# Four gated cross-attention and expert layers on eight cores: transfers and weight folds reordered, the latent query projection folded ahead of the experts, the output fold behind them

## The chip, the cores and the metric

The kernel runs as one program on the 8 cores of one Trainium2 chip (cores 0 to 3 are one die, 4 to 7 the other). Each core owns 128 of the 1024 token rows (4 batches of 256), with the whole batch's context beside them; no core waits for another. The metric is the device time of the slowest core, in microseconds.

## What is computed

Four layers, each a gated attention step and a gated feed-forward step on the residual x:

```python
x = x + tanh(g_xattn[0]) * graph_attention(ctx, layernorm(x))      # top-76 of 256 scores
x = x + tanh(g_ffn[0])   * sixteen_experts_top6_plus_shared(layernorm(x))
x = x + tanh(g_xattn[1]) * latent_attention(layernorm(x), ctx)
x = x + tanh(g_ffn[1])   * ternary_mlp(layernorm(x))               # weights rounded to -1, 0, 1
x = x + tanh(g_xattn[2]) * shared_key_attention(layernorm(x), ctx)
x = x + tanh(g_ffn[2])   * lora_experts_top2(layernorm(x))
x = x + tanh(g_xattn[3]) * causal_attention(layernorm(x), ctx)
x = x + tanh(g_ffn[3])   * adapter_experts_top2(layernorm(x))
```

The latent attention is the one that the change rewrites:

```python
q_hk  = (hidden_q @ Wq.T).reshape(b, s, H, K)              # 16 heads of 128
q_big = einsum('bshk,hkq->bshq', q_hk, w_kc_q)             # 192
q_r   = einsum('bshq,hqr->bhsr', q_big, W_qr)              # 64
k_r   = einsum('bld,hdr->bhlr', kv_rope, W_kr)
attn  = softmax(q_r @ k_r)
ctx_c = attn @ kv_rope                                     # 64
out   = einsum('bhsd,hkd->bshk', ctx_c, w_kc_kv).reshape(b, s, H * K) @ Wo.T
```

Everything is float32.

## The kernel before, in words

Tokens lie on the 128 partitions. The order of the work is written out by hand: each engine has one program (`block.sync`, `gpsimd`, `scalar`, `vector`, `tensor`), and `all_fills` (L73) lists in which order the eight banks of PSUM are filled; a bank is refilled when its reader has drained it. All loads come from one queue, SyncE's.

*Early part.* VectorE takes the 76th largest of 256 scores in rounds of MAX8 and MATCH_REPLACE8 (L686 to L698). Beside it TensorE multiplies weights with weights, which needs no token ("folds"), always for four heads at once: `fold_out` (L1026, products of wkv1 and wo1T, into PM), `fold_keys` (L1016, rotated context keys, into KR), `fold_mixed` (L1036) and `fold_mix` (L1049), which multiply w_kc_q with W_qr and turn the product, into CQ. ScalarE empties each bank. Between them stand fillers, `keep_busy` (L1057): matmuls of ones with ones that nobody reads. After `fold_mixed(1)` and `fold_mix(0)` comes the graph transposition (L1099); VectorE then adds to X (L717), normalises it (`normalise`, L635, with the inverse deviation from GpSimd's `rstd`, L353 to L357), and TensorE turns XN (`turn`), runs the router (L1114) and starts the experts. Folds mixed 2 and 3 and mix 1 to 3 lie in the waits behind the graph transposition, keys 2 and 3 after the experts' first group.

*Experts.* Seven groups of up to four chunks of 128 rows: `up(g)` (L1124) and `down(g)` (L1137).

*Latent attention.* After the experts `weight_sums` (L741) add up the ternary weights' absolute values; `latent_heads` (L1245) computes q_hk for four heads at a time from XT and wq1, `latent_queries` (L1258) multiplies by CQ; then `scores` (L1198), VectorE's `maxima` (L793, L795), ScalarE's exponentials (L528), VectorE's `scale` (L813), transpositions (L1180), `latent_values` and `latent_output` (L1228). VectorE's `thresholds` (L753 to L757) and `signs` (L747, L748) stand ahead of the first maxima, and so does `mean_remover` (L661). GpSimd's own `signs` (L385 to L387, four pieces) run beside. Behind them GpSimd has `rstd(3)` for the ternary layer's normalisation and then `head_keys` (L394, two operations of 128x2048), which spreads the keys of the shared attention over the heads and is needed at L1207.

*Ternary layer and the rest.* L1308 is its first product; then the shared attention, the lora experts, the causal attention and the adapter experts.

## Time and profile before

| | us |
|---|---|
| median of 3 runs | 193.07 |
| lowest and highest | 191.47, 193.68 |
| profiled execution: span of its slowest core (core 4) | 191.7 |
| spans of the eight cores | 186.3 to 191.7 |
| what lies around the span, taken as median less span | 1.4 |

The profile is of one execution on each core; all answers below are of core 4 unless they say otherwise. Busy shares on core 4: TensorE 87%, VectorE 52%, ScalarE 33%, GpSimd 28%. Times run from the first instruction of the span. In a timeline row stand start, length, engine, line, operation, output<-input, sizes, count, and in brackets the idle time ahead of it with what ended it. A float32 matmul shows as two MATMUL instructions, so "x6" behind a filler line is three fillers.

### The profile page before, as it was taken

The numbers are of one execution on the slowest core, as the hardware profiler recorded it, in microseconds if no ns is written. First come the engines' busy times: TensorE is split into PE (matmuls) and PEld (weight loads), VectorE is DVE, ScalarE is ACT, GpSimd is POOL, SyncE is SP. The second block draws the span as 40 slices with busy tenths as digits, with TensorE's granted clock in tenths as the row PEclk, the third lists the DMA queues.
The fourth block names the chain that finished last, engine by engine and source line by source line (L and its number), as shares of the span: only waits on it lengthen the run. The fifth ranks groups of instructions, "written<-read, shape, count | busy, mean of one in ns | idle before, by whom it ended". The sixth has DMA issues, their size and how long they took to land.

```text
span 191.7 us, 3108 instructions; the slowest of 8 cores (186.3 to 191.7 us)
## 1 busy us (share of the span) xinstructions
PE 166.6 (87%) x1168; PEld 128.7 (67%) x1168; DVE 99.6 (52%) x252; ACT 62.4 (33%) x178; POOL 53.0 (28%) x63
## 2 busy tenths in 40 slices
PE   7666899999999999659958779479989999999983
PEld 5322558887999999459836557379845777657682
DVE  0499920233444336913986972711359744388451
ACT  2132212253111112302265772101049802199110
POOL 3120000011000000102999992880011951120010
PEclk9999999999999999988996999956999999999998
DMA  4999999999999999994000000000000000000000
GB/s 60 233 241 232 240 229 281 313 298 294 284 297 259 254 266 206 333 292 173 1 2 3 0 2 0 0 3 0 0 2 0 3 0 0 3 2 0 3 0 29
DMA packets 15423, 23.20 MB, mean 121 GB/s; under 512 B 1528, under 2 KB 9840, under 8 KB 15408
## 3 DMA queue, kind: packets, MB, share of 16 engines
q1 hardware_dynamic: 15408, 23.00, 44.1%
q8 instruction: 9, 0.15, 0.3%
q14 instruction: 6, 0.05, 0.1%
HBM read 22.87 MB, written 0.13 MB: 120 GB/s over the span
## 4 chain that ended last, share of the span: by engine, by line
PE 61%; DVE 13%; ACT 8%; issue 7%; DMA 6%; SPq 4%; POOL 1%; DVEq 0%; ACTq 0%; POOLq 0%
PE PS L1124 12%; ACT W_g L528 6%; PE PS L1137 6%; DMA arena<-in_wo1T 6%; PE PS L1061 5%; PE PS L1308 4%; PE PS L1207 4%; PE PS L1180 4%; PE PS L1023 3%; PE PS L1245 3%; PE PS L1382 2%; DVE XN L635 2%; PE PS L1044 2%; PE PS L1372 2%; DVE W_g L813 2%
## 5 line engine op out<-in xcount | busy, mean ns | idle before, releaser
L528 ACT ACTIVATE W_g<-PS,NM,RS 128x256 f32<-128x256 f32 x48 | 26.3, 580 | 9.8 <-DVE NM L795 5.1
L356 POOL TENSOR_TENSOR RS<-MV,eps 128x1 f32<-128x1 f32 x8 | 1.8, 222 | 92.4 <-DVE MV L627 92.4
L1061 PE MATMUL PS<-ones 128*128 128x128 f32 x100 | 19.1, 336 | 1.1 <-DVE absum L655 1.1
L1061 PEld LDWEIGHTS PS<-ones 128*128 128x128 f32 x100 | 16.7, 240 | 4.0 <-issue 2.7
L1180 PEld LDWEIGHTS PS<-ident,W_g 128*128 128x128 f32 x96 | 11.2, 145 | 7.5 <-issue 7.2
L1180 PE MATMUL PS<-ident,W_g 128*128 128x128 f32 x96 | 13.3, 285 | 3.4 <-DVE W_g L813 3.3
L801 DVE TENSOR_REDUCE NM<-PS 128x2 f32<-128x512 f32 x16 | 11.0, 689 | 6.6 <-PE PS L1207 6.5
L764 DVE SCALAR_TENSOR_TENSOR gated<-early,PS 128x512 f32<-128x512 f32 (+2 forms) x7 | 4.4, 630 | 16.4 <-ACT early L499 16.4
L1245 PE MATMUL PS<-XT,arena 128*128 128x128 f32 x64 | 9.5, 314 | 3.9 <-issue 3.9
L1124 PE MATMUL PS<-XT,W_g 128*128 128x128 f32 x100 | 12.5, 277 | 0.0
L1124 PEld LDWEIGHTS PS<-XT,W_g 128*128 128x128 f32 x100 | 12.1, 192 | 0.4
L1124 PE MATMUL PS<-XT,W_u 128*128 128x128 f32 x100 | 12.3, 275 | 0.0
L385 POOL TENSOR_SCALAR less<-arena,thr 128x768 f32<-128x768 f32 x4 | 9.3, 2316 | 10.7 <-DVE thr L757 10.4
L1245 PEld LDWEIGHTS PS<-XT,arena 128*128 128x128 f32 x64 | 9.0, 227 | 4.4 <-issue 4.4
L499 ACT ACTIVATE early<-PS 128x512 f32<-128x512 f32 (+2 forms) x7 | 3.9, 551 | 24.7 <-PE PS L1124 24.7
L1137 PE MATMUL PS<-W_d,early 128*128 128x256 f32 x50 | 11.8, 379 | 0.0
L1124 PEld LDWEIGHTS PS<-XT,W_u 128*128 128x128 f32 x100 | 11.7, 192 | 0.0
L1033 PE MATMUL PS<-arena 128*64 128x256 f32 x32 | 7.9, 648 | 4.0 <-DMA arena<-in_wo1T 4.0
L437 ACT ACTIVATE W_d<-PS 128x512 f32<-128x512 f32 (+1 forms) x17 | 8.9, 575 | 6.1 <-PE PS L1180 3.2
L528 ACT ACTIVATION_READ_ACCUMULATOR W_g<-PS,NM,RS 128x1 f32 x48 | 10.6, 220 | 0.0
L1137 PEld LDWEIGHTS PS<-W_d,early 128*128 128x128 f32 x50 | 9.0, 190 | 1.0
L818 DVE COPY W_d<-PS 128x512 f32<-128x512 f32 x13 | 8.5, 681 | 2.3 <-PE PS L1180 2.3
(204 smaller groups left out, 307.5 us busy)
## 6 DMA issues: line engine op xcount, KB each, us to landing
W_g<-in_w_g SPq DMA_DIRECT2D x5, 512.0 KB, 10.0
W_u<-in_w_u SPq DMA_DIRECT2D x5, 512.0 KB, 9.9
W_d<-in_w_d SPq DMA_DIRECT2D x5, 512.0 KB, 13.0
arena<-in_wo1T SPq DMA_DIRECT2D x4, 512.0 KB, 8.3
arena<-in_wq SPq DMA_DIRECT2D x2, 1024.0 KB, 15.6
arena<-in_wkq1T SPq DMA_DIRECT2D x4, 384.0 KB, 12.6
arena<-in_w SPq DMA_DIRECT2D x1, 1408.0 KB, 10.2
arena<-in_wo SPq DMA_DIRECT2D x2, 512.0 KB
```

The costliest lines, as they stand in the source:

```text
L385: pool.tensor_scalar(less[:, 0, 0:n], w, thr[:, 1, matrix:matrix + 1], None, ALU.is_lt)
L437: last = act.activation(dst, src(PS[:, bank, :]), ACT.Copy)
L528: last = act.activation(PR[:, n, k * S:(k + 1) * S], PS[:, bank, i * S:(i + 1) * S], ACT.Exp, bias=NM[:, n, k:k + 1], scale=RS[:, :], accu ...
L801: dve.tensor_reduce(NM[:, n, 2 * x:2 * x + 2], PS[:, bank, :].rearrange("p (i s) -> p i s", i=2), AX, ALU.max, negate=True).then_inc(raw_m ...
L818: dve.tensor_copy(PT[:, x, n * 512:(n + 1) * 512], PS[:, bank, :]).then_inc(drained[bank], 1)
L1033: last = mm(PS[rows:rows + DC, bank, at:at + D], wkv1[:, 4 * n + h, :], wo1T[:, 4 * n + h, :], start=True, stop=True)
L1061: mm(PS[:, bank, 0:P], ones[:, :], ones[:, :], start=True, stop=True)
L1124: last = mm(PS[:, bank, f * P:(f + 1) * P], w[:, c, (c0 + f) * P:(c0 + f + 1) * P], XT[:, c, :], start=c == 0, stop=c == 1)
L1137: last = mm(PS[:, bank, 0:D], H[:, g % 2, f * P:(f + 1) * P], W_d[:, c0 + f, :], start=c0 + f == 0, stop=c0 + f == CH0 - 1)
L1180: last = pe.transpose(PS[:, banks[t], k * P:(k + 1) * P], PR[:, n, k * S + t * P:k * S + (t + 1) * P], ident[:, :])
L1207: last = mm(PS[:, bank, :], (q3 if causal else XT)[:, c, :], keys, start=not causal, stop=True)
L1245: last = mm(PS[:, bank, h * P:(h + 1) * P], wq1[:, c, at:at + P], XT[:, c, :], start=c == 0, stop=c == 1)
```

## The change

1. **Transfers.** Each group's weights are packed into one array, one transfer for each group of experts (`experts0` to `experts6`) and of folds (`mix1`, `wq1`, `out1`). The order on SyncE's queue was: out group 0, rope tables, ident, out groups 1 to 3, wkr1, mix groups, router, experts, k3/v3, kT2, ternary weights, wq1, late weights. It is now: rope tables, ident, wkr1, four times (mix1, wq1), router, experts 0 and 1, kT2, experts 2 to 6, k3/v3, ternary weights, four times out1, late weights.
2. **Folds.** All of `fold_keys`, `fold_mixed`, `fold_mix` and a new `fold_query` (wq1 with CQ, into GQ) run ahead of the graph transposition, with one filler between the keys and three between all others. `fold_out` runs within the latent attention. The experts' buffer is one tile, WE, whose parts are reused.
3. **Latent queries.** `latent_heads` is gone; `latent_queries` multiplies GQ with XT directly.
4. **Fillers.** Three instead of two after qk, three after the scores sim, ten ahead of the turn of the experts' XN and two behind it; the two ahead of the first latent scores are gone.
5. **VectorE.** All three `weight_sums` after the latent centring; `thresholds` after the first maxima, `signs(0)` and `signs(1)` among the later ones; `mean_remover` goes to GpSimd.
6. **GpSimd.** `rstd(1)` now waits behind the last `fold_mixed`, and `head_keys(KZ2)` stands behind `rstd(1)` instead of behind `rstd(3)`.
7. **ScalarE.** The copies of the identity and the mask to bfloat16 (L508, L510) move from the experts' end to ahead of the shared attention's turn; the qk bank is emptied before the gates' tanh.

```diff
-            for n in range(4):
-                fold_out(n)
+            keep_busy(FILLER, 6)
             pe.wait_ge(kv_ready, 1)
...
-            fold_keys(0)
-            keep_busy(FILLER, 6)
-            fold_keys(1)
-            keep_busy(FILLER, 6)
-            fold_mixed(0)
-            keep_busy(FILLER, 6)
-            fold_mixed(1)
-            fold_mix(0)
+            for n in range(4):
+                fold_keys(n)
+                keep_busy(1, 6)
+            for n in range(4):
+                keep_busy(FILLER, 6)
+                fold_mixed(n)
+                keep_busy(FILLER, 6)
+                fold_mix(n)
+                keep_busy(FILLER, 6)
+                fold_query(n)
...
-            fold_mixed(2)
-            fold_mixed(3)
-            fold_mix(1)
+            keep_busy(10, 5)
             turn("moe")
-            fold_mix(2)
-            fold_mix(3)
-            keep_busy(1, 5)
+            keep_busy(2, 5)
...
+            def fold_query(n):
+
+                pe.wait_ge(query_loaded[n], 16)
+                wait_drained(pe, "fold", "mix", n)
+                bank = begin("fold", "query", n)
+                for h in range(4):
+                    for c in range(2):
+                        last = mm(PS[:, bank, c * D + h * DC:c * D + (h + 1) * DC],
+                                  wq1[:, 4 * n + h, c * P:(c + 1) * P], CQ[:, 4 * n + h, :], start=True, stop=True)
+                end(last, "fold", "query", n)
...
-            rstd(1)
...
+            rstd(1)
...
+            pool.wait_ge(keys2_loaded, 32)
+            wait_filled(pool, "fold", "query", 3)
+            head_keys(KZ2, kT2, keys2_ready)
             rstd(2)
...
             rstd(3)
-            pool.wait_ge(side_loaded, SIDE)
-            wait_filled(pool, "latent", "h", 3)
-            head_keys(KZ2, kT2, keys2_ready)
...
                 bank = begin("latent", "q", x)
                 for i in range(4):
-                    for e in range(2):
-                        h = 8 * x + 2 * i + e
-                        last = mm(PS[e * DC:(e + 1) * DC, bank, i * P:(i + 1) * P], CQ[:, h, :], QH[:, h, :],
-                                  start=True, stop=True)
+                    pair = 4 * x + i
+                    for c in range(2):
+                        last = mm(PS[:, bank, i * P:(i + 1) * P], GQ[:, c, pair * P:(pair + 1) * P], XT[:, c, :],
+                                  start=c == 0, stop=c == 1)
...
-            latent_heads(0)
-            latent_heads(1)
+            latent_queries(0)
+            latent_queries(1)
+            wait_drained(pe, "latent", "q", 0)
+            scores("latent", 0)
             pe.wait_ge(abs_ready, 3)
...
+            fold_out(0)
             scores("latent", 1)
-            latent_queries(1)
+            fold_out(1)
             turned("latent", 0)
```

TensorE, the early part, before. L1023 is a key fold, L1044 a mixed fold, L1054 a mix fold, L1061 fillers, L1099 the graph transposition:

```order
L1061 MATMUL PS<-ones 128x128 x3
L1023 MATMUL PS<-kvT,arena 64x256 x4
L1061 MATMUL PS<-ones 128x128 x3
L1023 MATMUL PS<-kvT,arena 64x256 x4
L1061 MATMUL PS<-ones 128x128 x3
L1044 MATMUL PS<-arena 64x128 x8
L1061 MATMUL PS<-ones 128x128 x3
L1044 MATMUL PS<-arena 64x128 x8
L1054 MATMUL PS<-ident,gated 128x128 x2
L1099 MATMUL PS<-ident,early 128x128 x2
L1044 MATMUL PS<-arena 64x128 x16
```

The same place now (L1039 fillers, L1011 mixed, L1021 mix, L1031 the new query fold, L1076 the graph transposition, L948 the turn of XN; the rows at "..." repeat the first seven for groups 1 to 3):

```order
L1039 MATMUL PS<-ones 128x128 x4
L1011 MATMUL PS<-arena 64x128 x8
L1039 MATMUL PS<-ones 128x128 x3
L1021 MATMUL PS<-ident,gated 128x128 x2
L1039 MATMUL PS<-ones 128x128 x3
L1031 MATMUL PS<-PM,arena 128x64 x8
L1039 MATMUL PS<-ones 128x128 x3
...
L1031 MATMUL PS<-PM,arena 128x64 x8
L1076 MATMUL PS<-ident,early 128x128 x2
L1039 MATMUL PS<-ones 128x128 x10
L948 MATMUL PS<-ident,XN 128x128 x2
```

The graph transposition moves from behind mixed 1 and mix 0 to behind all twelve folds of the loop, and no fold is left between it and the turn.

GpSimd, before: `rstd(3)`, the head keys, and `rstd(4)`'s first operation:

```order
L356 TENSOR_TENSOR RS<-MV,eps 128x1
L357 TENSOR_TENSOR RS<-RS,neg_half 128x1
L394 TENSOR_TENSOR arena<-kT,headmask 128x2048 x2
L356 TENSOR_TENSOR RS<-MV,eps 128x1
L357 TENSOR_TENSOR RS<-RS,neg_half 128x1
```

GpSimd, now, around `rstd(1)`: the two pads of the ternary weights, `rstd(1)`, the head keys:

```order
L359 MEMSET arena 128x4x64
L361 MEMSET arena 64x256
L339 TENSOR_TENSOR RS<-MV,eps 128x1
L340 TENSOR_TENSOR RS<-RS,neg_half 128x1
L378 TENSOR_TENSOR arena<-kT,headmask 128x2048 x2
L339 TENSOR_TENSOR RS<-MV,eps 128x1
```

The two large operations now stand directly behind the inverse deviation of the experts' normalisation; before, they stood directly behind that of the ternary layer's.

VectorE, from the latent centring (L642) to the first maxima (L793), before:

```order
L642 TENSOR_SCALAR XN<-X,MV 128x256
L741 TENSOR_REDUCE absum<-arena 128x1 x2
L753 TENSOR_SCALAR mean_w<-PS 128x3
L756 TENSOR_SCALAR thr<-mean_w 128x3
L757 TENSOR_SCALAR thr<-mean_w 128x3
L747 TENSOR_SCALAR less<-arena,thr 128x768
L748 SCALAR_TENSOR_TENSOR arena<-arena,thr,less 128x768
L747 TENSOR_SCALAR less<-arena,thr 128x768
L748 SCALAR_TENSOR_TENSOR arena<-arena,thr,less 128x768
L661 MEMSET off_mean 128x128
L662 TENSOR_SCALAR less_mean<-ident 128x128
L793 TENSOR_REDUCE NM<-PS 128x2
```

The same place now (L622 centring, L716 weight sums, L767 and L769 maxima, L728 to L732 thresholds, L781 and L787 the scaling):

```order
L622 TENSOR_SCALAR XN<-X,MV 128x256
L716 TENSOR_REDUCE absum<-arena 128x1 x3
L767 TENSOR_REDUCE NM<-PS 128x2
L769 TENSOR_SCALAR NM<-NM,RS 128x2
L767 TENSOR_REDUCE NM<-PS 128x2
L769 TENSOR_SCALAR NM<-NM,RS 128x2
L728 TENSOR_SCALAR mean_w<-PS 128x3
L731 TENSOR_SCALAR thr<-mean_w 128x3
L732 TENSOR_SCALAR thr<-mean_w 128x3
L781 RECIPROCAL DEN<-DEN 128x4
L787 TENSOR_TENSOR WE<-WE,DEN 128x1024
```

The signs have left the place ahead of the first maxima, and the third weight sum has come in.

## Rows read from the trace of the kernel before

**Rows 1.** Cores: span, mean granted clock.
```profile
core 1: 186.3 us, clock 0.975
...
core 4: 191.7 us, clock 0.961
...
core 6: 191.1 us, clock 0.942
```

**Rows 2.** Chain that ended last, core 4, first 47 us: start, us, what.
```profile
22.21 1.28 PE PS L1061 x6
23.49 1.90 PE PS L1023 x8
25.39 1.58 PE PS L1061 x6
...
30.45 1.96 PE PS L1044 x16
...
41.20 2.77 PE PS L1124 x24
...
44.30 1.87 PE PS L1023 x16
```

**Rows 3.** TensorE timeline of core 6, 26 to 35 us: start, us, instruction.
```profile
26.53 0.94 PE L1061 MATMUL PS<-ones 128*128 128x128 f32 x6
27.39 1.15 PE L1044 MATMUL PS<-arena 96*64 96x128 f32 x16
...
34.24 1.58 PE L1124 MATMUL PS<-XT,W_g 128*128 128x128 f32 x12 [0.77 <-issue]
```

**Rows 4.** Windows of core 2 (engines' busy us, granted clock, DMA share, GB/s).
```profile
20.00:37.00 17.00, 16.46 (x90) 12.32 (x92) 5.91 (x22) 3.11 (x7) 0.00 (x0) 0.52 1.06 280
```

**Rows 5.** Timeline of core 4, GpSimd and VectorE, 6 to 41 us.
```profile
6.93 0.55 POOL L357 TENSOR_TENSOR RS<-RS,neg_half 128x1 f32<-128x1 f32 x1
...
37.04 0.48 DVE L717 SCALAR_TENSOR_TENSOR X<-PS,CA,X 128x256 f32<-128x256 f32 x1 [11.90 <-PE PS L1099]
...
39.14 0.41 DVE L635 TENSOR_SCALAR XN<-X,MV,RS 128x256 f32<-128x256 f32 x1 [0.94 <-POOL RS L357]
```

**Rows 6.** Chain of core 4, end of the experts and after.
```profile
77.23 1.06 PE PS L1160 x4
...
83.85 5.43 PE PS L1245 x32
...
126.27 8.47 PE PS L1308 x48
```

**Rows 7.** VectorE timeline of core 1, 77 to 91 us.
```profile
77.77 0.47 DVE L647 SCALAR_TENSOR_TENSOR X<-PS,TG,X 128x256 f32<-128x256 f32 x1
...
79.23 3.40 DVE L741 TENSOR_REDUCE absum<-arena 128x1 f32<-128x1536 f32 x2
...
90.28 0.68 DVE L793 TENSOR_REDUCE NM<-PS 128x2 f32<-128x512 f32 x1
```

**Rows 8.** Timeline of core 4, VectorE and GpSimd, 89 to 95 us.
```profile
89.98 2.64 POOL L385 TENSOR_SCALAR less<-arena,thr 128x768 f32<-128x768 f32 x1 [10.42 <-DVE thr L757]
90.57 1.54 DVE L748 SCALAR_TENSOR_TENSOR arena<-arena,thr,less 128x768 f32<-128x768 f32 x1
...
94.85 0.68 DVE L793 TENSOR_REDUCE NM<-PS 128x2 f32<-128x512 f32 x1
```

**Rows 9.** Timeline of core 4, VectorE and GpSimd, 114 to 126 us.
```profile
114.47 1.82 POOL L387 TENSOR_TENSOR arena<-arena,less 128x768 f32<-128x768 f32 x1
...
119.25 0.48 DVE L647 SCALAR_TENSOR_TENSOR X<-PS,TG,X 128x256 f32<-128x256 f32 x1 [3.15 <-PE PS L1228]
...
121.35 7.21 POOL L394 TENSOR_TENSOR arena<-kT,headmask 128x2048 f32<-128x2048 f32 x2
...
121.42 3.68 DVE L635 TENSOR_SCALAR XN<-X,MV,RS 128x256 f32<-128x256 f32 x1 [1.01 <-POOL RS L357]
```

**Rows 10.** ScalarE timeline of core 4, 74 us.
```profile
74.26 0.71 ACT L510 ACTIVATE maskb<-mask 128x256 bf16<-128x256 f32 x2
```

More of the change, by code:

```diff
@@ L73, in all_fills @@
 def all_fills():
-    order = [(4, ("qk", 0)), (5, ("sim", 0)), (4, ("sim", 1))]
-    order += [(n, ("fold", "out", n)) for n in range(4)]
-    order += [(3, ("kr", 0)), (0, ("fold", "keys", 0)), (1, ("fold", "keys", 1)), (2, ("fold", "mixed", 0))]
-    order += [(3, ("fold", "mixed", 1)), (7, ("fold", "mix", 0)), (6, ("graph", 0))]
-    order += [(2, ("fold", "mixed", 2)), (3, ("fold", "mixed", 3)), (0, ("fold", "mix", 1)), (7, ("moe", "turn", 0))]
-    order += [(1, ("fold", "mix", 2)), (6, ("fold", "mix", 3))]
-    order += [(7, ("moe", "router", 0))]
+    order = [(4, ("qk", 0)), (5, ("sim", 0)), (4, ("sim", 1)), (3, ("kr", 0))]
+    order += [(bank, ("fold", "keys", n)) for n, bank in enumerate((0, 1, 2, 7))]
+    for n, banks in enumerate(((3, 0, 1), (2, 7, 3), (0, 1, 2), (7, 3, 0))):
+        order += [(bank, ("fold", what, n)) for bank, what in zip(banks, ("mixed", "mix", "query"))]
+    order += [(6, ("graph", 0)), (7, ("moe", "turn", 0)), (7, ("moe", "router", 0))]
     for g in range(NG):
@@ L314, in _ @@
             sp.dma_start(wk_3[:, :], a["wk_3"]).then_inc(kv3_loaded, 16)
             sp.dma_start(wv_3[:, :], a["wv_3"]).then_inc(kv3_loaded, 16)
-            for dst, name in ((kT2[:, :, :], "kT2"), (headmask[:, :], "headmask"), (mask[:, :], "mask")):
-                sp.dma_start(dst, a[name]).then_inc(side_loaded, 16)
-            wait_filled(sp, "fold", "keys", 3)
+            wait_filled(sp, "fold", "mixed", 3)
             sp.wait_ge(pool_pads, 2)
@@ L373, in _ @@
             pool.tensor_tensor(VV[:, :, :], r1[:, :, :], r2[:, :, :], ALU.add).then_inc(kv_ready, 1)
-            rstd(1)
-            wait_filled(pool, "fold", "keys", 3)
+            pool.memset(off_mean[:, :], -1.0 / D)
+            pool.wait_ge(ident_loaded, 16)
+            pool.tensor_scalar(less_mean[:, :], ident[:, :], -1.0 / D, None, ALU.add).then_inc(centre_ready, 1)
+            wait_filled(pool, "fold", "mixed", 3)
             pool.memset(w12[:, :, H1:CH1 * P], 0.0).then_inc(pool_pads, 1)
@@ L457, in centred_out @@
                     for w, at in parts])
+            evacuate(("qk", 0), *[(qk0[:, k, :], lambda ps, k=k: ps[k * DC:(k + 1) * DC, 0:S]) for k in range(2)])
             act.wait_ge(first_loaded, N_FIRST)
@@ L597, in _ @@
             centred_out("wb", (wb_2, 0))
+            act.wait_ge(side_loaded, SIDE)
+            act.activation(identb[:, :], ident[:, :], ACT.Copy)
+            for x in range(2):
+                last = act.activation(maskb[:, x, :], mask[:, :], ACT.Copy)
+            last.then_inc(bf16_ready, 1)
             turn_out("shared")
@@ L848, in _ @@
             centre()
-            weight_sums(1)
-            weight_sums(2)
-            thresholds()
-            dve.wait_ge(thr_ready, 1)
-            signs(0)
-            signs(1)
-            mean_remover()
-            def query_out(what, k, dst, first):
-                bank = wait_filled(dve, "latent", what, k)
-                dve.tensor_copy(dst[:, first:first + 4, :], PS[:, bank, :].rearrange("p (i s) -> p i s", i=4)) \
-                    .then_inc(drained[bank], 1)
+            for k in range(3):
+                weight_sums(k)
             dve.wait_ge(rstd_ready, norms[0])
             maxima(0, halves=2)
-            query_out("h", 3, QH, 12)
+            thresholds()
             scale(0)
@@ L1151, in _ @@
             end(mm(PS[:, bank, 0:P], sel_e[:, :], CT[:, :], start=True, stop=True), "moe", "spread", 0)
-            for g in range(1, NG):
+            down(0)
+            for g in range(2, NG):
                 up(g)
@@ L1266, in _ @@
             end(mm(PS[:, bank, 0:4], ones[:, :], absum[:, :], start=True, stop=True), "abs", 0)
-            latent_heads(2)
-            latent_queries(0)
-            for n in range(4):
-                wait_drained(pe, "fold", "keys", n)
-            keep_busy(2, 1)
-            wait_drained(pe, "latent", "q", 0)
-            scores("latent", 0)
-            latent_heads(3)
+            fold_out(0)
             scores("latent", 1)
-            latent_queries(1)
+            fold_out(1)
             turned("latent", 0)
@@ L1279, in _ @@
             scores("latent", 2)
+            fold_out(2)
             latent_values(0)
@@ L1282, in _ @@
             turned("latent", 1)
+            fold_out(3)
+            for n in range(4):
+                wait_drained(pe, "fold", "out", n)
             latent_output(0)
```

245 lines of the change are left out of this document (109 added, 136 removed).

## The prediction

> **What bounds the kernel now.** I read the cores first, then the chain that ended last, then timelines of the places it names. The spans differ by 5 us between cores without any core waiting for another [rows 1], so each core has to be followed on its own; the slowest sets the time. The chain has three stretches that the change touches.
>
> First, the early part. On core 4 TensorE runs at 1.2 GHz up to about 36 us: three fillers take 1.28 us, a key fold 1.90, fillers with the switch to the next fold 1.58, a mixed fold 1.96 [rows 2]. On core 6, whose clock had risen before, the same fillers take 0.86 (26.53 to 27.39) and the same fold 1.14; its first expert product starts at 34.24 instead of 41.20 [rows 2, 3]. Core 2 stood at a granted clock of 0.52 of full speed from 20 to 37 [rows 4]. VectorE's part is over long before: it idles 11.9 us ahead of L717, for TensorE [rows 5]. So TensorE, and its clock, bound the start of the experts.
>
> Second, the experts: TensorE without a gap from 41.20 to 77.23 [rows 2, 6], DMA already ahead of it.
>
> Third, from there to the first maxima (L793). Core 4 needs 17.6 us (77.23 to 94.85), core 1 only 12.5 (77.77 to 90.28) [rows 6 to 8]: core 4 starts its L1245 at 83.85, for wq1, and with a clock that had fallen, 5.43 us for 16 matmuls against 3.7 at the pace of L1124. On both VectorE's two signs then stand ahead of the maxima. Later the ternary normalisation L635 takes 3.68 us where the same operation took 0.41 [rows 5, 9]: GpSimd's head keys start at 121.35, 0.07 us ahead of it. Behind that idle time TensorE runs at 1.2 GHz again: L1308 needs 8.47 us for 24 matmuls, 5.5 at L1124's pace (2.77 us for 12) [rows 2, 6].
>
> **Part by part.** All of it for a core like 4; times within the span.
>
> *Early part.* GpSimd is free for the rope products at 7.5 [rows 5]; with them, the turn of VV and three fillers the key folds can start at about 11 (estimate). At 1.2 GHz: four keys, 4 x 1.90 = 7.6; three single fillers with their switch, 1.58 - 2 x 0.43 = 0.7 each, 2.2; end at 20.8. Weights come in time: 5.2 MB stand ahead of the router's, some 19 us at the 280 GB/s of this stretch [rows 4]. Now the loop. Its first group at 1.2 GHz: four fillers 2.0, mixed 1.96, three fillers 1.6, two transposes 0.5, three fillers 1.6: 28.5. The clock is the unknown. The bounds are core 6 (up since before 26) and the stretch of cores 2 and 4, where fillers and folds in turn left it at 1.2 GHz for over 14 us. Keys with one filler each are thinner than what core 4 ran, the loop (fillers, transposes, full-width weights) is denser, so I take the rise inside its first group, at 28.5. Then the query fold, 16 instructions of L1124's weight width at 0.115 = 1.8, to 30.3, and three groups at 2.4 GHz, each 3 x 0.86 + 1.14 + 0.3 + 1.8 = 5.8: **loop end 47.7**.
>
> Graph transposition 0.4, to the start of XN 2.1 (37.04 to 39.14), to 50.2. Here `rstd(1)` releases VectorE and GpSimd at once, and GpSimd goes on to the head keys, whose kT2 lies 8.3 MB into the queue, about 33 us at that rate. That is the place of [rows 9] moved to the experts: XN 3.7 instead of 0.41, to 53.9. XN's end to first expert product, 1.65 as before: 55.5 against 41.20, **+14.3**. The ten fillers cover 2.2 us at 2.4 GHz; about 3.6 us idle are left, as ahead of L1308, so I add 2.4 us for a clock that falls (bounds 0 and the 3.0 lost in L1308). The keys that leave the experts give 1.9 [rows 2]. **Experts end at 92.0, +14.8.** Transfers are no bound there: all the experts' weights lie within 15.3 MB, 55 us at that rate.
>
> SBUF's ports are where the Trainium skill speaks (SBUF — State Buffer, Who interferes with whom): a `tensor_scalar` between SBUF tensors can take the port pair shared with GpSimd, and whoever issues first holds it for the whole instruction. The trace agrees with 3.68 against 0.41 us where GpSimd was first. By the same rule an XN that issued first would cost nothing; that is a rival below.
>
> *To the first maxima.* VectorE: 1.46 from L647 to the first sum, three sums at 1.70, 6.6 [rows 7]. TensorE: k3 and v3 1.9, turn and copy about 1.0, 32 instructions of queries 3.7, half a score 0.5: 7.1, at 2.4 GHz and with no wait for a load. So 7.1 instead of 17.6: **-10.5** (core 1: -5.4). The 64 instructions of `latent_heads` are gone; the 32 of GQ with XT stand for them and for those with CQ.
>
> *Latent attention.* 24.4 us now from first maxima to L647 (94.85 to 119.25) [rows 8, 9]. In comes VectorE's signs, 4.6 us (89.98 to about 94.6) [rows 8], and `fold_out` on TensorE (four at 0.94, half of L1023's 1.87), which waits anyway for VectorE here; ScalarE gets 1.8 us of copies beside its exponentials. Bounds for the signs 0 and 4.6, since VectorE has idle time between its steps; middle, **+2.3**. GpSimd's signs need 26.3 us from the thresholds (89.98 to 116.29) [rows 8, 9]; these now come 2.8 after the first maxima, so `rstd(3)` is free 36.2 after the experts' end, where the statistics are ready at 35.1: XN ends at 37.4, L1308 starts at 38.6, against 49.0 now. That is **-10.4** in all since the experts' end: -10.5, +2.3, the 3.3 us of the freed XN and this 1.1 us wait (core 1: -5.3).
>
> *L1308.* Idle time ahead of it falls under 2 us, so the clock stays: **-3.0**. *ScalarE* copies identity and mask ahead of the shared turn: 0.7 [rows 10] and the identity, **+0.9**, nothing there hides it. Bank order and transfer shapes I cost at nothing: TensorE hides them in both parts.
>
> **The sum:** +14.8 - 10.4 - 3.0 + 0.9 = +2.3. On core 1, whose experts end at 77.7 now: +14.3 - 5.3 - 3.0 + 0.9 = +6.9, a span of 193.2 [rows 1], where core 4 comes to 194.0: the cores draw level, since the wait for wq1 that parted them is gone. The profiled execution's time is its span of 191.7 and about 1.4 around it, which is the median; so 193.07 + 2.3 = **195.4 us**.
>
> **Rivals.**
>
> *A, the clock rises at the first fillers on every core* (about 11 us). For it: three fillers more before 11 us, and core 6 shows a rise in this part. Against it: cores 2 and 4 did not rise in 14 us of fillers and folds [rows 2, 4], and the slowest of eight counts. Keys 4 x 1.35 = 5.4, four groups at 5.8: loop end 39.6, 8.1 earlier: **187.3**. Not slower but clearly faster: this is the other side, decided where the slowest core's loop ends before about 45.
>
> *B, XN is not caught at the experts* (VectorE issues first, or kT2 lands late). For it: 0.07 us decided it in [rows 9]. Against: the two engines are released by the same operation, `rstd`, as there. Without it 3.3 us and the fallen clock's 2.4 go: **189.7**.
>
> *C, the clock rises one group later on some core.* A group at 1.2 GHz is 3 x 1.58 + 1.96 + 0.5 + 3.4 = 10.6, 4.8 more than at 2.4: **200.2**. For it: eight cores draw, the last one counts.
>
> *D, the latent part gives back what it got:* signs cost all 4.6 and the copies on ScalarE sit in its chain: +2 to +4 on the forecast, inside its range.
>
> **How the numbers follow.** Forecast (with D) 0.42, own range 193 to 198; A 0.25; B 0.13; C 0.15; 0.05 for no difference. A measurement tells about 1% from no change (191.1 to 195.0). Faster by over 1%: A and most of B, 0.32. Within: 0.14 of the forecast, 0.04 of B, and the rest, 0.21. Slower: 0.47. The range, 187 to 200, reaches to A and C.
>
> **What would show it.** The graph transposition at 45 to 49 us on most cores; XN of the experts at 3.7 us with GpSimd's head keys beside it; the experts' end near 92; first maxima 7 us behind it; the ternary XN at 0.4 us and its products at 5.5. The prediction is wrong if the transposition comes before 41 on all cores (A), if XN takes 0.4 (B), or if the first maxima follow by more than 9 us.

## The result, and the profile after

The changed kernel takes 198.81 us (median of 4, 197.86 to 209.02), the kernel before 192.56 in the same comparison; the ratio is 1.034, 95% interval 1.029 to 1.040. Forecast were 195.4 us and +1.2%, 2.3 us more than the 193.07 of before; measured are 6.2 us more. A second comparison, the run called e16 below, gave 1.032 (1.024 to 1.039). In all that follows, ratios leave out executions more than 1.5% above the fastest of their kernel; where a few cores are late by chance this leaves too little for a ratio (e3, e4, e5, e10, e15), so spans of cores are given there.

The cores of the profile after, against [rows 1]:

```profile
core 2: 196.1 us, clock 0.953
core 3: 189.5 us, clock 0.963
...
core 5: 192.1 us, clock 0.941
```

Seven cores lie at 188.1 to 192.1 us, one alone at 196.1. Timeline of TensorE on that core 2, early part (L990 key folds, L1011 mixed, L1039 fillers, L1021 mix, L1076 graph transposition), which answers to [rows 2]:

```profile
11.22 1.97 PE L990 MATMUL PS<-kvT,arena 64*64 64x256 f32 x8
...
21.00 2.08 PE L1039 MATMUL PS<-ones 128*128 128x128 f32 x8
23.00 1.98 PE L1011 MATMUL PS<-arena 96*64 96x128 f32 x16
24.91 1.65 PE L1039 MATMUL PS<-ones 128*128 128x128 f32 x6
...
26.73 0.83 PE L1039 MATMUL PS<-ones 128*128 128x128 f32 x6
...
30.04 1.09 PE L1011 MATMUL PS<-arena 96*64 96x128 f32 x16
...
45.19 0.39 PE L1076 MATMUL PS<-ident,early 128*128 128x128 f32 x2
```

and the same on core 3:

```profile
11.00 1.08 PE L990 MATMUL PS<-kvT,arena 64*64 64x256 f32 x8
...
17.39 1.09 PE L1011 MATMUL PS<-arena 96*64 96x128 f32 x16
...
37.85 0.39 PE L1076 MATMUL PS<-ident,early 128*128 128x128 f32 x2
```

The trace holds no clock record ahead of the first rise, so here the level is read from durations: a key fold takes 1.97 us on core 2 (1.2 GHz) and 1.08 on core 3 (2.4 GHz). Core 2 rises at 26.7 (six filler matmuls 1.65 us at 24.91, 0.83 at 26.73), core 3 at 10.8; seven cores rose by 12.6. Core 2 reaches the transposition 7.3 us behind core 3, and 6.6 of it are left at the end of the spans. The forecast's sign, a transposition at 45 to 49 us "on most cores", holds on this one core of eight; the others have it at 37.7 to 38.9.

Then XN of the experts, GpSimd and VectorE of core 2, the place forecast from [rows 9]:

```profile
47.81 7.21 POOL L378 TENSOR_TENSOR arena<-kT,headmask 128x2048 f32<-128x2048 f32 x2
47.88 3.68 DVE L615 TENSOR_SCALAR XN<-X,MV,RS 128x256 f32<-128x256 f32 x1 [1.03 <-POOL RS L340]
...
51.61 0.69 PE L948 MATMUL PS<-ident,XN 128*128 128x128 f32 x2 [3.80 <-DVE XN L615]
```

XN took 3.68 us beside the head keys, as forecast, and TensorE idled 3.80 behind its fillers. The windows of core 2 (busy us by engine, granted clock, DMA share, GB/s) show what the clock did then:

```profile
50.00:57.00 7.00, 5.39 (x25) 5.39 (x26) 3.61 (x13) 1.09 (x4) 5.02 (x2) 0.54 0.97 305
67.00:73.00 6.00, 6.00 (x39) 5.67 (x39) 1.93 (x4) 0.60 (x1) 0.00 (x0) 0.81 0.72 237
```

It fell to 1.2 GHz at 50.6 and rose at 57.4, and within the experts it stood at 0.81 for 7 us, which no row of before shows. The latent attention of core 2, VectorE, against [rows 8, 9]:

```profile
98.69 0.69 DVE L767 TENSOR_REDUCE NM<-PS 128x2 f32<-128x512 f32 x1 [1.27 <-PE PS L1169]
...
103.06 1.23 DVE L787 TENSOR_TENSOR WE<-WE,DEN 128x1024 f32<-128x1024 f32 x1
...
106.98 2.45 DVE L723 SCALAR_TENSOR_TENSOR arena<-arena,thr,less 128x768 f32<-128x768 f32 x1
...
111.58 1.87 DVE L787 TENSOR_TENSOR WE<-WE,DEN 128x1024 f32<-128x1024 f32 x1
...
114.13 2.45 DVE L723 SCALAR_TENSOR_TENSOR arena<-arena,thr,less 128x768 f32<-128x768 f32 x1
...
121.32 2.50 DVE L787 TENSOR_TENSOR WE<-WE,DEN 128x1024 f32<-128x1024 f32 x1
...
128.91 0.48 DVE L627 SCALAR_TENSOR_TENSOR X<-PS,TG,X 128x256 f32<-128x256 f32 x1 [3.15 <-PE PS L1199]
...
131.08 0.41 DVE L615 TENSOR_SCALAR XN<-X,MV,RS 128x256 f32<-128x256 f32 x1 [1.01 <-POOL RS L340]
```

and GpSimd beside it (of four pieces of signs the last operation of each, and the first of all):

```profile
100.93 2.22 POOL L369 TENSOR_SCALAR less<-arena,thr 128x768 f32<-128x768 f32 x1 [8.02 <-DVE thr L732]
...
106.45 2.16 POOL L371 TENSOR_TENSOR arena<-arena,less 128x768 f32<-128x768 f32 x1
...
113.76 2.00 POOL L371 TENSOR_TENSOR arena<-arena,less 128x768 f32<-128x768 f32 x1
...
120.92 1.82 POOL L371 TENSOR_TENSOR arena<-arena,less 128x768 f32<-128x768 f32 x1
...
128.16 1.80 POOL L371 TENSOR_TENSOR arena<-arena,less 128x768 f32<-128x768 f32 x1
```

From the first maxima (98.69) to the addition (128.91) it is 30.2 us, 24.4 before. VectorE's chain has two pairs of signs in it, and L723 takes 2.45 us where the same operation took 1.54 [rows 8]; L787 takes 1.23 once and then 1.87, 1.72 and 2.50. Cores 3 and 7 look like core 2. On the other five L723 takes 1.54, and the scalings 1.22 and 2.05 in the end, but L722 ahead of L723, 0.61 and 0.72 us on core 2, takes 1.6 to 2.2; core 4, where GpSimd's L371 runs from 107.47 to 109.32:

```profile
107.56 2.18 DVE L722 TENSOR_SCALAR less<-arena,thr 128x768 f32<-128x768 f32 x1
```

Which operation is lengthened differs from core to core; the part is long on all (29.5 to 31.2 us). GpSimd's signs need 29.0 us from the thresholds (100.93 to 129.96) instead of 26.3, and end just ahead of the statistics that `rstd(3)` waits for. The two chains end together. The ternary layer came as forecast: first product of the ternary layer on the chain, against [rows 6],

```profile
132.66 5.60 PE PS L1267 x48
```

### The profile page after: what moved, and what is told of

It reads as the page before. It is cut to its first block, busy times and chain, and to the rows that moved or that the text cites. A ratio compares the mean times of both kernels' runs of the same rounds, so it can differ in the third digit from the quotient of the medians.

```text
span 196.1 us, 3268 instructions; the slowest of 8 cores (188.1 to 196.1 us)
## 1 busy us (share of the span) xinstructions
PE 177.6 (91%) x1256; PEld 140.6 (72%) x1256; DVE 100.5 (51%) x249; ACT 63.2 (32%) x179; POOL 55.7 (28%) x62
## 3 DMA queue, kind: packets, MB, share of 16 engines
q1 hardware_dynamic: 7040, 23.10, 37.7%
## 4 chain that ended last, share of the span: by engine, by line
PE 71%; DVE 14%; ACT 8%; issue 4%; POOL 1%; DVEq 0%; ACTq 0%; POOLq 0%
PE PS L1096 13%; PE PS L1039 12%; PE PS L1109 6%; ACT WE L502 6%; PE PS L1178 4%; PE PS L990 4%; PE PS L1031 4%; PE PS L1267 3%; PE PS L1151 3%; PE PS L1011 3%; DVE arena L723 3%; PE PS L1341 2%; DVE WE L787 2%; DVE XN L615 2%; PE PS L1215 2%
## 5 line engine op out<-in xcount | busy, mean ns | idle before, releaser
L1039 PE MATMUL PS<-ones 128*128 128x128 f32 x188 | 33.5, 323 | 1.1 <-DVE absum L635 1.1
L1039 PEld LDWEIGHTS PS<-ones 128*128 128x128 f32 x188 | 29.0, 228 | 6.5 <-issue 5.2
L502 ACT ACTIVATE WE<-PS,NM,RS 128x256 f32<-128x256 f32 x48 | 26.3, 580 | 9.2 <-POOL NM L402 5.0
L1096 PEld LDWEIGHTS PS<-XT,WE 128*128 128x128 f32 x200 | 25.9, 210 | 0.3
L1096 PE MATMUL PS<-XT,WE 128*128 128x128 f32 x200 | 26.1, 294 | 0.0
L1151 PEld LDWEIGHTS PS<-ident,WE 128*128 128x128 f32 x96 | 11.3, 147 | 10.3 <-issue 9.9
L1151 PE MATMUL PS<-ident,WE 128*128 128x128 f32 x96 | 13.6, 289 | 5.5 <-DVE WE L787 5.5
L421 ACT ACTIVATE WE<-PS 128x512 f32<-128x512 f32 (+3 forms) x20 | 10.3, 552 | 14.3 <-PE PS L981 4.9
L1109 PE MATMUL PS<-WE,early 128*128 128x256 f32 x50 | 12.3, 391 | 0.0
L502 ACT ACTIVATION_READ_ACCUMULATOR WE<-PS,NM,RS 128x1 f32 x48 | 10.6, 220 | 0.0
L370 POOL TENSOR_SCALAR arena<-arena,thr 128x768 f32<-128x768 f32 x4 | 9.8, 2459 | 0.0
```

The source lines that it names most:

```text
L370: link(pool.tensor_scalar(w, w, thr[:, 0, matrix:matrix + 1], None, ALU.is_gt))
L421: last = act.activation(dst, src(PS[:, bank, :]), ACT.Copy)
L502: last = act.activation(PR[:, n, k * S:(k + 1) * S], PS[:, bank, i * S:(i + 1) * S], ACT.Exp, bias=NM[:, n, k:k + 1], scale=RS[:, :], accu ...
L1039: mm(PS[:, bank, 0:P], ones[:, :], ones[:, :], start=True, stop=True)
L1096: last = mm(PS[:, bank, f * P:(f + 1) * P], w[:, c, f * P:(f + 1) * P], XT[:, c, :], start=c == 0, stop=c == 1)
L1109: last = mm(PS[:, bank, 0:D], H[:, g % 2, f * P:(f + 1) * P], E_d[g][:, f, :], start=c0 + f == 0, stop=c0 + f == CH0 - 1)
```

## The experiments

e1 to e4, e5 to e8, e9 to e12 and e13 to e16 were each run together on one chip, a different one each time. Times given are medians; the kernel before stood beside them at 192.6, 191.4, 192.2 and 192.3 us, so a difference between runs of two chips is uncertain by about 1 us.

**e1, head keys one event later.** `wait_filled(pool, "fold", "query", 3)` ahead of `head_keys(KZ2)` became

```diff
+            wait_filled(pool, "moe", "router", 0)
```

> GpSimd's head keys for the shared attention wait for the router's product instead of the last query fold, so they can no longer start beside the experts' normalisation. Theory: XN of the experts takes 0.41 us instead of 3.68 on every core, and TensorE's idle time ahead of the router shrinks by the same 3.3 us, so the granted clock falls on fewer cores there: the experts' end comes 3.3 to 5.7 us earlier than in the changed kernel on each core, the time 193 to 195.5 us against 198.8. Rival: what XN gains is lost behind it, because the head keys' 7.2 us of GpSimd now slow VectorE's router part or the first gates: less than 1.5 us faster.

Measured 200.18 us, ratio 1.037 (1.028 to 1.045): no gain. XN took 0.41 us on all cores, but TensorE of all cores then stood for 5.48 us at L1117, the transposition of the router's weights CM; core 1:

```profile
42.45 2.92 PE L1096 MATMUL PS<-XT,WE 128*128 128x128 f32 x24
50.85 0.38 PE L1117 MATMUL PS<-ident,CM 128*16 128x128 f32 x1 [5.48 <-DVE CM L710]
51.03 5.75 PE L1096 MATMUL PS<-XT,WE 128*128 128x128 f32 x32
```

The rival holds: VectorE's chain of small operations for CM now lay beside the head keys (two operations of 3.60 us, from 42.75 and 46.31), and two of its operations over 16 columns ended only with them:

```profile
43.44 2.94 DVE L702 TENSOR_SCALAR SC<-EX,RZ 128x16 f32<-128x16 f32 x1
...
47.03 2.91 DVE L706 TENSOR_TENSOR CM<-SC,REP 128x16 f32<-128x16 f32 x1
```

At 48.4 the clock fell, this time under the second group's products (5.75 us for 32 instructions, 3.74 in the changed kernel).

**e2, VectorE's signs behind the latent attention's last copy** (moved from among the maxima).

> VectorE's two pairs of signs operations (6.2 us in the changed kernel) stand behind the last copy of the latent attention instead of ahead of maxima 2 and 3. Theory 1, two chains end together there: the last exponentials come 4 to 6 us earlier, but the next normalisation doesn't, since rstd(3) still waits for GpSimd's own signs, which end 29 us after the thresholds: the time stays within 1 us of the changed kernel's. Theory 2, VectorE's chain alone bounds the latent part: the output addition comes 3 to 5 us earlier and the time goes down by as much.

201.62 us, ratio 1.037 (1.023 to 1.051): no gain, as in theory 1, though its "within 1 us" of 198.8 was missed by 1.8. On core 1 the addition came 26.5 us after the first maxima, but XN waited 3.70 us for `rstd(3)` behind GpSimd's signs, and in that idle time the clock fell for 6.8 us, so from XN to the ternary layer's addition it took 12.0 us instead of 9.8.

**e3, e4, e15, the four cases of signs.** In e4 GpSimd's signs are cut to one column, in e15 VectorE's, in e3 both; what is cut leaves ternary weights unrounded.

> GpSimd's four signs pieces are left out but for one column (so half of the ternary weights stay as they are). If the two engines slow each other in SBUF: VectorE's operations L723 take 1.55 us instead of 2.45 and L787 1.2 to 1.6 instead of up to 2.5, and the latent attention (first maxima to the addition) 3.5 to 4.5 us less than 30.2. If they don't: those operations keep their lengths, the latent attention stays at 30, and the time within 0.5 us.

> The signs of both engines are left out but for one column (all but one of the three ternary matrices' parts stay as they are). Theory: the latent attention loses the 6.2 us of VectorE and what GpSimd cost it, and ends 9 to 10.5 us after less time: first maxima to the addition 20 to 21.5 us instead of 30.2. Rival: the part is bound by the chain exponentials, turn, values, which the forecast took at 24.4 less nothing: 24 us, 6 us less only.

> The changed kernel with VectorE's signs left out but for one column (half of the first ternary matrices' weights stay as they are), GpSimd's signs kept: the fourth case beside none (23.1 to 24.4 us from first maxima to the latent addition), VectorE's alone (24.4) and both (29.7 to 31.1). Theory 1, the two lengthen each other: 24.5 to 26 us here. Theory 2, GpSimd's signs by themselves slow the chain of exponentials and scalings: 28 us or more. In both the ternary product waits for GpSimd, so the time is 0 to 2 us less than the changed kernel's.

| signs kept | first maxima to addition, eight cores |
|---|---|
| neither (e3) | 23.1 to 24.6 us |
| VectorE (e4) | 24.3 to 24.4 |
| GpSimd (e15) | 23.8 to 25.9 |
| both (changed kernel) | 29.5 to 31.2 |

Against 23.1 each alone costs 1.2 to 1.3 us on most cores; together they cost 6.4 to 8.1. (In e3 the three cores at 24.4 to 24.6 are those whose clock fell to 1.2 GHz for 3.4 us in this part; in e15 all cores had such a fall but the one at 23.8. So of GpSimd's 1.3 most may be this fall. It does not explain the last row: core 4 of before and core 3 of the changed kernel both had the clock at 1.2 GHz for 3.4 us in this part, and took 24.4 and 30.2 us; core 0 had 10.2 us of it and took 29.5.) So e3's expectation of 20 to 21.5 was too low (the chain of exponentials alone is 23 long, its rival), and e4's 3.5 to 4.5 too small; e15 came as in theory 1. e4 also shows what the second operation of VectorE's signs (L723 of the changed kernel) takes undisturbed, on all cores:

```profile
97.17 1.02 DVE L722 SCALAR_TENSOR_TENSOR arena<-arena,thr,less 128x768 f32<-128x768 f32 x1
```

That is 1.02 us, not the 1.55 expected: the 1.54 of [rows 8] was already lengthened beside GpSimd. In the changed kernel's core 2 the four operations of VectorE's signs take 6.2 us (3.3 undisturbed) and the four scalings 7.3 (4.9). The output fold with its copies on ScalarE stands in this part in all four cases, so in the 23.1 too. The medians are 193.49 (e4) and 191.88 (e3), both with late cores in nearly all executions. In e15 VectorE of core 0 was done long ahead of GpSimd:

```profile
115.04 0.48 DVE L627 SCALAR_TENSOR_TENSOR X<-PS,TG,X 128x256 f32<-128x256 f32 x1 [3.15 <-PE PS L1199]
...
121.11 0.41 DVE L615 TENSOR_SCALAR XN<-X,MV,RS 128x256 f32<-128x256 f32 x1 [4.90 <-POOL RS L340]
```

Its best execution took 191.38, the others 198.8 to 199.1 with late cores: taking VectorE's part away frees nothing while GpSimd's is in the way. Its expectation for the time, 0 to 2 us less than the changed kernel's, was missed: 198.84 against 197.10 for e16 on the same chip.

**e5, head keys in the experts' third group** (`wait_filled(pool, "moe", "u", 2)` in their place).

> The head keys wait until the experts' third group is computed. Theory (where they stand costs what VectorE does beside them on the way to the experts: XN 3.3 us in the changed kernel, 5.48 us of waiting for the router's weights CM in the run before): XN 0.41 us, TensorE waits less than 1 us ahead of the transposition of CM, the clock's fall there costs less, and the experts' end comes 3 to 6 us earlier than in the changed kernel (Xgr to end of experts 39 to 42 us instead of 45 on most cores). Rival: 7.2 us of GpSimd in the third group slow VectorE there so that TensorE waits as long as it did: within 1 us of the changed kernel.

XN 0.41 us, no wait at the transposition of CM, and no fall of the clock before 90 us on any core. From the start of XN to the experts' end it is 36.4 us on all eight, 42.5 to 45.2 in the changed kernel (40.7 to 42.5 in e16, without the 0.81): a larger gain than expected. The median is 192.04, since late cores stay (188.8 to 190.1 in the profile, the others 182.3 to 182.8); the one of ten executions without a late core took 184.83.

**e6, three more fillers behind sim.**

```diff
-            keep_busy(FILLER, 6)
+            keep_busy(2 * FILLER, 6)
             pe.wait_ge(kv_ready, 1)
```

> Three more fillers behind the scores sim (six instead of three), nothing else. Theory: the time is that of the cores whose clock rises at about 27 us instead of 11 (at least one of eight in each execution shown so far, 6.5 to 7 us behind its neighbours at the graph transposition); with more fillers ahead of the key folds no core rises after 16, the slowest core's graph addition comes at 39 to 41 instead of 45.7, the others' 0 to 1.3 us later, and the time is 4 to 6 us less than the changed kernel's. Rival: which core rises late is not decided by the fillers: late cores stay and all are 1.3 us later, so 1 us slower than the changed kernel.

191.45 us (191.36 to 192.21 in ten executions), ratio 1.006 (1.003 to 1.009). No core in ten executions is late; graph additions come at 38.7 to 39.8:

```profile
core 3: 187.3 us, clock 0.967
...
core 6: 189.2 us, clock 0.955
```

This is 5.6 us below the changed kernel's 197.1 of e16 (another chip; by the ratios to the kernel before, 1.006 against 1.032, it is 5.0), for 1.3 us of matmuls that nobody reads.

**e7, one filler instead of three at the loop's twelve places.**

> One filler instead of three at each of the twelve places of the fold loop. Theory: on cores with a risen clock TensorE bounds the loop and a filler costs 0.24 us there, less what the copies of a fold's result need: 3 to 5 us earlier at the graph addition (34 to 35 instead of 38.3). On cores that come into the loop at the low clock the rise comes later still, so their addition stays at 45 or later and with it the time: within 2 us of the changed kernel's. Rival: the clock does not depend on these fillers, all cores gain, and the time falls by 3 to 5 us.

204.51 us, ratio 1.068 (1.060 to 1.076). Early cores gain 2 us (addition at 35.8 to 36.8), but a late core now stays at 1.2 GHz through the whole loop; core 2:

```profile
30.01 1.98 PE L1011 MATMUL PS<-arena 96*64 96x128 f32 x16
...
33.68 3.65 PE L1031 MATMUL PS<-PM,arena 128*128 128x64 f32 x16
...
52.68 0.63 PE L1076 MATMUL PS<-ident,early 128*128 128x128 f32 x2
```

A query fold takes 3.65 us where core 2 of the changed kernel needed 1.97 after its rise. That late cores would stay within 2 us was wrong: they lost 7.6. So without the fillers in the loop a late core does not rise there.

**e8, weight sums, thresholds and signs beside the experts.** The ternary weights' transfer moves ahead of the experts' last three groups; a weight sum behind each of groups 0 to 2, thresholds and VectorE's signs behind groups 3 and 4; GpSimd's `rstd(2)` ahead of its last piece.

```diff
+                if g < 3:
+                    weight_sums(g)
+                if g == 3:
+                    thresholds()
+                    dve.wait_ge(thr_ready, 1)
+                if g in (3, 4):
+                    signs(g - 3)
```

> The ternary weights' transfer moves ahead of the experts' last three groups; the weight sums, the thresholds and both engines' signs then run beside the experts (VectorE's all, of GpSimd's four pieces three and most of the last). Theory: the latent attention takes 23 to 24.5 us from first maxima to its addition, as in the runs with signs left out, instead of 30.2; first maxima follow the experts' end by 6.8 to 7.8; the experts get 0 to 1.5 us longer since VectorE has idle time in each group. The time is 5 to 8 us less than the changed kernel's. Rival: GpSimd's signs now slow VectorE's products in the experts so that TensorE waits in each group: less than 3 us gained.

191.90 us, ratio 1.003 (0.999 to 1.007), every execution with one to three late cores (189.6 to 190.2 against 181.4 to 183.0). First maxima to addition: 22.7 to 24.4 us.

**e9, e5 and e6 together.**

> The two edits together, of e5 (head keys in the experts' third group) and e6 (three more fillers behind sim). Theory: no core rises late, the span is that of the early cores of e5, 182 to 183 us, plus up to 1, and the time 184.5 to 186 in every execution. Rival: the edits share their gain (both act on the clock), 188 or more.

185.91 us (185.87 to 186.03), ratio 0.970 (0.962 to 0.978). All cores 182.7 to 183.8. From e6 to e9 the edit is the head keys' place alone, and the medians differ by 5.5 us, the spans by 4.6 to 5.4.

**e10 and e11, all three, and with the thin loop.**

> Head keys in the third group, three more fillers behind sim, and the weight sums, thresholds and signs beside the experts (as in e8). Theory: the sum of the three, from e9's 184.5 to 186 another 5.5 to 7 less: 178 to 180.5 us. Rival: the head keys now push GpSimd's signs 4 us back, so that they end within the latent attention and slow VectorE there again: 181 to 183.

> As e10, and one filler instead of three at each of the twelve places of the fold loop. Theory: the clock, once up at the loop's start on every core, stays up through it, as on the early cores of e7, and the graph addition comes 2 to 3 us earlier: 1.5 to 3 us less than e10. Rival: on some core the thinner loop is reached before the clock rises, which shows as one core 15 to 20 us behind: 195 or more.

Both missed. e10: 182.26 to 187.6 in three executions, one of 203.1. e11: 189.17, ratio 0.976 (0.963 to 0.988). In the profile of e11 no core was late at its first rise, so its rival fell too; the loss lies in the experts, 43.8 to 45.0 us long from XN. TensorE and VectorE of core 4 in e11:

```profile
58.06 3.78 PE L1112 MATMUL PS<-WE,early 128*128 128x256 f32 x8 [4.35 <-DVE early L755]
```

```profile
52.04 1.75 DVE L719 TENSOR_REDUCE absum<-arena 128x1 f32<-128x1536 f32 x1 [6.73 <-DMA arena<-in_w3T]
...
55.14 2.87 DVE L755 TENSOR_TENSOR early<-hidden,WB 128x512 f32<-128x512 f32 x1
```

The first weight sum waited on VectorE for a transfer that landed at 52, with the second group's products queued behind it, and L755 was held by the head keys (2.87 us instead of 0.69; GpSimd's first one ran from 53.85 to 57.45). TensorE idled 4.35 us and its clock was at 1.2 GHz from 56.6 to 63.4.

**e12, the kernel before with twelve fillers behind sim.**

> The kernel before with twelve fillers behind sim, ahead of its output folds, nothing else. This asks how much of the early part is the clock alone. Theory: every core rises by about 16 us, its graph addition comes at 27 to 30 us instead of 36 to 38, but the experts then wait for their transfers (core 6 of the profile of before, 8 us early at its addition, ended its experts only 1.5 us early) and the latent heads for wq1: the time falls by 0 to 2 us. Rival: no load bounds them and the time falls by 6 us or more.

191.06 us, ratio 0.998 (0.993 to 1.003). The clock rose on all cores by 13.9, but on six it fell again at 17.6 to 21.8, where the output folds wait for their weights; core 1:

```profile
16.14 1.08 PE L1033 MATMUL PS<-arena 128*64 128x256 f32 x8 [1.15 <-DMA arena<-in_wo1T]
19.48 1.98 PE L1033 MATMUL PS<-arena 128*64 128x256 f32 x8 [2.25 <-DMA arena<-in_wo1T]
...
24.06 1.97 PE L1023 MATMUL PS<-kvT,arena 64*64 64x256 f32 x8
```

So the part of the expectation that has the clock stay up failed on six cores; fillers alone don't do it. That the changed order, with no transfer awaited in the fold loop, is what holds the clock is argued from this wait and not tested by itself. The two cores that kept it had their graph addition at 27.5 and 28.6: core 0 still ended at 190.8, its first maxima at 95.3, core 7 at 184.1, its first maxima at 88.7.

**e13 and e14, two weight sums behind the second group, one behind the third, head keys behind the transposition of CM; e14 with the thin loop.**

> As e10, with the first weight sum one group later (two behind the second group, one behind the third) and the head keys behind the transposition of CM. In e10 and e11 VectorE waited up to 6.7 us for the ternary weights ahead of the second group's products, and a product of the third group took 2.87 us beside the head keys: TensorE waited 0.9 to 4.4 us and in e11 its clock fell in the experts. Theory: without both, no wait of TensorE in the experts over 0.5 us, experts as long as in e9 (36.4 us from XN to their end), all cores 174.5 to 177 us, time 177.5 to 179 in all executions. Rival: the head keys now slow the second group's products and TensorE waits there instead: 180 or more.

> As e13 with one filler instead of three at the twelve places of the fold loop. Theory: 2 to 3 us less than e13, since TensorE bounds the loop at the risen clock: 175 to 177. Rival: the experts then start before their weights and the gain is waited away, or a fallen clock costs it: within 1 us of e13 or slower.

e13: 179.59 us (178.78 to 181.30), ratio 0.943 (0.930 to 0.955), just above the expected 177.5 to 179. e14: 180.04, ratio 0.939 (0.926 to 0.953), no better than e13, as its rival says; on two cores of its profile the clock fell at 62. In e13 TensorE does not wait in the experts (XN to their end 36.6 us), and the latent attention takes 23.0 to 24.1; VectorE of core 0 with L800, the scaling, at its own length, and GpSimd, whose signs now end at 93 (one piece is left beside the first scaling):

```profile
86.39 0.69 DVE L780 TENSOR_REDUCE NM<-PS 128x2 f32<-128x512 f32 x1 [6.28 <-PE PS L1179]
...
102.62 1.23 DVE L800 TENSOR_TENSOR WE<-WE,DEN 128x1024 f32<-128x1024 f32 x1
...
109.35 0.48 DVE L630 SCALAR_TENSOR_TENSOR X<-PS,TG,X 128x256 f32<-128x256 f32 x1 [3.15 <-PE PS L1209]
```

```profile
64.84 2.64 POOL L372 TENSOR_SCALAR less<-arena,thr 128x768 f32<-128x768 f32 x1 [10.43 <-DVE thr L735]
...
90.45 2.90 POOL L374 TENSOR_TENSOR arena<-arena,less 128x768 f32<-128x768 f32 x1
```

**e16, the changed kernel again**, beside e13 to e15.

> The changed kernel once more, beside the others on one chip. Asked: whether the granted clock of 0.81 for 4 to 15 us within the experts (all cores of its profile and of e1 and e2, most of e3 and e4, no core of e5 to e12) belongs to the chip or to the kernel. If to the kernel, it shows again; if to the chip or the moment, it does so in all four kernels of this call or in none. Time as before, 197.5 to 200.

197.10 us (197.06 to 197.43), two or three late cores in each execution (194.7 to 195.3 against 186.3 to 188.2), a little under the expected 197.5 to 200. No core shows a clock of 0.81, while core 4 of the first profile had it for the whole stretch; first the window of that, then the same core in e16:

```profile
61.00:75.00 14.00, 14.00 (x87) 13.15 (x86) 5.24 (x8) 1.19 (x2) 0.00 (x0) 0.81 0.63 216
```

```profile
61.00:75.00 14.00, 14.00 (x104) 13.19 (x103) 6.21 (x9) 1.57 (x4) 0.00 (x0) 1.00 0.61 215
```

It is therefore not a property of the kernel alone. It shows in the profile of the result and on all or some cores of e1 to e4, which ran on one chip, and on no core of e5 to e16, on three other chips, though all eight cores run the same dense products there at 1.00. What sets it stays open. The Trainium skill (TensorE: Matmul & The Clock Gate, Seeing it yourself) has a peak-current limiter that takes a whole die to 13/16 of the clock once three of its cores run dense matmuls. The level agrees (0.81). The whole die agrees in the profile of the result, where cores 4 to 7 all have it for 15 us from about 60.6, and not in e4, where cores 6 and 7 have it for 15 us and cores 4 and 5 not at all. That three dense cores suffice does not agree: e5 to e16 have eight and never show it.

## Why the prediction was wrong

Step by step, on core 2, whose span is 196.1 where the forecast's was 194.0:

| step | forecast | measured | difference |
|---|---|---|---|
| key folds, at 1.2 GHz | 11 to 20.8 | 11.22 to 21.0 | right |
| start of XN | 50.2 | 47.88 | -2.3 |
| XN | 3.7 | 3.68 | right |
| XN's end to the experts' end | 38.1 | 39.3 | +1.2 |
| to the first maxima | 7.1 | 7.8 | +0.7 |
| first maxima to the ternary XN's end | 30.3 | 32.8 | +2.5 |
| L1267, which was L1308 | -3.0 | 5.6 against 8.47, -2.9 | right |
| copies ahead of the shared turn | +0.9 | +0.9 | right |
| around the span | 1.4 | 2.06 | +0.7 |

The differences add up to 2.8 us, from 195.4 to this execution's 198.16. The median lies 0.65 above that execution, and the kernel before came out 0.5 below its 193.07, which makes the +2.3 of the forecast the measured +6.2.

**The step that failed** is "In comes VectorE's signs, 4.6 us ... Bounds for the signs 0 and 4.6 ... middle, +2.3". The latent attention got 5.8 us longer, outside those bounds. Both engines' signs were costed, each at the duration it had in the trace of before; but the four cases show that each alone costs at most 1.3 us on most cores and that the rest arises only with both: GpSimd's lengthen VectorE's signs and scalings, and GpSimd's own get longer too, 29.0 us instead of 26.3. [Rows 8] held a trace of it that went unread, the 1.54 us that are 1.02 undisturbed (e4), and [rows 9] held the risk, XN's 3.68. Of the 5.8 us, 2.3 were in the forecast and 1.1 more were covered by its wait of XN for GpSimd; the rest is, to rounding, the 2.5 of the table. What moving the signs, sums and thresholds out of this part is worth shows in e9 to e13, 6.3 us by the medians, and in the part itself, 30.2 us in e9 and 23.0 in e13.

Rival D named the size: +2 to +4 on the forecast, where the latent attention came 3.5 above it. Its reasons were the full 4.6 us of VectorE's signs and the copies on ScalarE. VectorE's signs alone cost 1.2 (e4), and the copies stand in the 23.1 us of e3, so that it fitted was luck.

Smaller terms: to the first maxima the kernel needs 7.8 us instead of 7.1, because "half a score 0.5" is 1.24 us from the scores' start (97.45) to the first maxima (98.69). The loop of folds was forecast 2.5 us too long (each group at 2.4 GHz takes 5.3 us, not 5.8, and the rise came 1.8 us before the forecast's). And 8.3 MB at 280 GB/s are 30 us, not the 33 that the prediction has for kT2, without effect here.

**The clock.** "the slowest of eight counts" was right, and so was the forecast for the slowest core, whose clock rose at 26.7 us where 28.5 was forecast. What was wrong is the form: rivals A (all cores at 11) and the forecast (rise at 28.5) are not two possible results but both present in one execution, core by core. In the changed kernel's executions of 197.86, 198.16 and 199.46 us one to three cores of eight were late, in e16 two or three. e6 confirms it from the other side: with no late core the changed kernel is at 191.4, before's level, which was rival A's mechanism, though not its time (187.3). A's sum has XN's stall and the fallen clock in it; the 4.1 us that it lacks are the steps of the table over again: on core 6 of e6, the slowest, 0.8 us in the experts, 0.7 to the first maxima, 1.8 from there to the ternary XN and 0.8 around the span.

**The head keys** were priced right in sum: 3.3 for XN and 2.4 for the clock are 5.7, and moving them is worth 5.5 (e6 to e9). But e1 shows that rival B, "XN is not caught", need not give its 3.3 + 2.4: with the two operations 2.3 us later (42.75 against 0.07 us ahead of XN's 40.54) XN is free and the wait moves to CM. B's other case, VectorE first by a moment, was not run.

**Not priced at all:** the 0.81 clock in the experts, at most 1.3 us on core 2 (7 us at 0.81 instead of 1.00). It can account for the +1.2 of the experts (late cores of e16, without it, need 38.2 us from XN's end to the experts', forecast 38.1), and the -2.3 of the early part hides it in the sum. The time around the span was taken as median less a span that belonged to another execution; over the later executions it was 1.75 to 2.19 us.

The Trainium skill (SBUF — State Buffer, Who interferes with whom) says that whoever issues first holds the shared ports for the whole instruction (said of VectorE's two-port modes), and that a VectorE instruction with two SBUF inputs contends with one of GpSimd that reads SBUF. The trace agrees where GpSimd runs a TENSOR_TENSOR: L787 was issued at 121.32 behind GpSimd's L371 of 120.92 and ended at 123.82, 1.08 us after that (122.74), its own length being 1.23. It does not agree on the whole instruction where GpSimd runs a TENSOR_SCALAR: L787 was issued at 111.58 behind L370 (111.48 to 113.68), took 1.87 us and ended at 113.45, ahead of it. The prediction used the part on who issues first for XN, and left the part on two SBUF inputs out for the signs and scalings.

## What to carry to other kernels

Put a helper engine's long work where the other engine that shares its SBUF ports has slack in every stage: the head keys and the signs, unchanged in amount, cost about 12 us where they stood (5.5 from e6 to e9, 6.3 from e9 to e13) and leave TensorE without a wait in the experts where they stand in e13. Two pieces of work that are nearly free one at a time can cost 6 us together, so leaving out one of them alone says little about its price. Where a clock rises by chance on some cores, look at each core's first rise before anything else, since the slowest of eight draws sets the time; 1.3 us of extra matmuls ahead of the thin folds were worth five to six here. A wait written ahead of queued work (e11's weight sum) has to be checked against the landing time of what it waits for.

## What was not expected of the hardware

- Several kinds of VectorE operation, issued behind a running TENSOR_TENSOR of GpSimd, ended only after it: XN at 51.56 (GpSimd's first head-key operation, 3.60 us, ends at 51.41), L702 of e1 (16 columns) 2.94 us instead of 0.23, L723 2.45 instead of 1.02, L787 2.50 instead of 1.23. The addition L627, which reads PSUM and one tensor in SBUF, was not held: 0.48 us at 128.91 beside GpSimd's 128.16 to 129.96. TENSOR_REDUCE kept its length: in e11 a weight sum took 1.75 us alone (52.04) and 1.75 beside the second head-key operation (58.04).
- The granted clock had a third level, 0.81, for 4 us (e1) to 15 us (core 4 of the changed kernel) in full work, in the result's profile and in e1 to e4, and on no core of e5 to e16.
- The clock's fall can come after the wait that caused it: on core 1 of the changed kernel TensorE idled from 41.5 to 45.28, was at work again, and fell at 46.7 for 3.4 us, so that the experts' first 24 instructions (12 matmuls) took 4.55 us instead of 2.92 (e5, e13). The wait was paid twice.
